# Laying a graph layer's edges out by their source's block of 128 nodes, so that 128x128 one-hots serve its sums and softmax

**Profiler page.** How to read it: one execution, slowest core, us unless ns; L and a number is a source line. 1 busy time by engine, 2 the same in 40 slices (tenths; PEclk the granted TensorE clock), 3 DMA queues, 4 the chain that set the end, 5 groups by cost and what they waited for, 6 DMA issues and landing times. The chain is left out here.

```text
span 1266.6 us, 16597 instructions
## 1 busy us (share of the span) xinstructions
PE 1060.9 (84%) x5289; PEld 869.6 (69%) x5289; DVE 889.9 (70%) x1704; ACT 640.0 (51%) x969; POOL 314.3 (25%) x269
## 2 busy tenths in 40 slices
PE   4949986699997888779798597479999999999864
PEld 3727765488885666668686475367888888888653
DVE  3548878988865656946774545438888888888656
ACT  4443321243432434644464252257888888888551
POOL 0017742155510000000000000255444444442010
PEclk9978995599998898899898797779999999999987
DMA  5084002144412006010003301374454444452100
GB/s 177 34 341 135 3 2 67 36 130 124 128 46 84 1 1 232 1 34 1 1 1 142 91 1 50 109 211 96 91 99 99 97 94 95 94 99 50 25 0 33
DMA packets 46566, 99.94 MB, mean 79 GB/s; under 512 B 14016, under 2 KB 14016, under 8 KB 45888
## 3 DMA queue, kind: packets, MB, share of 16 engines
q0 software_dynamic: 21504, 50.61, 18.0%
q1 hardware_dynamic: 22912, 44.66, 10.1%
q10 hardware_dynamic: 2112, 4.19, 0.9%
HBM read 86.87 MB, written 12.58 MB: 79 GB/s over the span
## 5 line engine op out<-in xcount | busy, mean ns | idle before, releaser
L182 PE MATMUL ps<-parts 128*128 128x512 f32 x792 | 197.6, 411 | 40.6 <-DVE parts L169 39.6
L182 PEld LDWEIGHTS ps<-parts 128*128 128x128 f32 x792 | 156.9, 200 | 80.9 <-DVE parts L169 27.7
L1443 POOL DMA_INDIRECT g<-xa_dram,src_i x64 | 70.7, 1105 | 567.7 <-POOLq L65 454.6
L1449 POOL DMA_INDIRECT g<-xb_dram,dst_i x64 | 100.8, 1576 | 56.8 <-DMA g<-xa_dram,src_i 47.0
L139 PE MATMUL ps<-W2h,hh 128*128 128x512 f32 x256 | 101.1, 395 | 4.6 <-DVE hl L1490 4.6
L1577 PE MATMUL ps<-oh,mh 128*128 128x512 f32 x256 | 99.8, 390 | 1.1 <-DVE ml L1509 1.1
L139 PE MATMUL ps<-W2l,hh 128*128 128x512 f32 x256 | 100.5, 393 | 0.0
L139 PE MATMUL ps<-W2h,hl 128*128 128x512 f32 x256 | 100.1, 391 | 0.0
L1577 PE MATMUL ps<-oh,ml 128*128 128x512 f32 x256 | 99.6, 389 | 0.0
L451 POOL DMA_INDIRECT wA<-v_dram,dst_i x64 | 71.4, 1116 | 111.8 <-DVE xT L536 94.9
L837 POOL DMA_INDIRECT sg<-s_dram,pair_i x64 | 64.1, 1001 | 108.0 <-DMA s_dram<-wB 88.8
(11 more groups left out here) (303 smaller groups left out, 2511.9 us busy)
## 6 DMA issues: line engine op xcount, KB each, us to landing
s_dram<-wB SPq DMA_DIRECT2D x4, 2048.0 KB, 6.8
wB<-in_L_gnn_W_dram SPq DMA_DIRECT2D x4, 2048.0 KB, 12.0
wA<-in_L_gnn_W_dram SPq DMA_DIRECT2D x3, 2048.0 KB, 11.3
wB<-in_L_gnn_W_dram SPq DMA_DIRECT2D x1, 4096.0 KB, 15.3
ea<-in_edge_attr_dram SPq DMA_DIRECT2D x1, 2048.0 KB, 11.0
wA<-in_L_gnn_Wfc_dram SPq DMA_DIRECT2D x1, 2048.0 KB, 20.0
wA<-in_L_gnn_Wq_dram ACTq DMA_DIRECT2D x1, 1024.0 KB, 5.6
wA<-in_L_gnn_Wk_dram ACTq DMA_DIRECT2D x1, 1024.0 KB, 11.2
```

What stands on the lines that cost most here:

```text
L182: m = pe.matmul(self.ps[:, bank + n, :], a[:, i % 2, 0, cols], b[:, i % 2, 1, :], start=first and j == 0, stop=last and j == 2)
L1443: pool.indirect_dma_start(g[:, b % 2, u, :], None, st["xa_dram"], Offset(ap=cx.src_i[:, tile:tile + 1], axis=0)).then_inc(s_a[(b % 2) * B ...
L1449: pool.indirect_dma_start(g[:, b % 2, u, :], None, st["xb_dram"], Offset(ap=cx.dst_i[:, tile:tile + 1], axis=0), compute_op=ALU.add).then_ ...
```

**Starting point.**

| what | value |
|---|---|
| median of 3 runs | 1269.39 us (1268.48 to 1270.88) |
| profiled execution | 1268.4 us |
| span of its profile | 1266.6 us |
| PE busy | 1060.9 us (84%) |
| DVE busy | 889.9 us (70%) |
| ACT busy | 640.0 us (51%) |
| POOL busy | 314.3 us (25%) |

**Reference program.**

```python
q = (z @ Wq + bq).reshape(L, H, D)      # L = 512, H = 8, D = 64; k and v likewise
scores = jnp.einsum('ehd,ehd->eh', q[row], k[col]) * scale + bias   # row = src, col = dst
m = jax.ops.segment_max(scores, row, num_segments=L)
p = jnp.exp(scores - m[row])
ssum = jax.ops.segment_sum(p, row, num_segments=L)
alpha = p / ssum[row]
out = jax.ops.segment_sum(alpha[:, :, None] * v[col], row, num_segments=L)
```

**Patch.**

`setup` is merged into `attention_scores`. There the edges are ranked by the block of 128 nodes that holds their src: masks, matmuls with a triangle and a prefix matrix, and small VectorE operations give each edge a slot, with each block padded to whole tiles, so that there are 68 tiles where there were 64. GpSimd scatters a row of 10 numbers for each edge (8 biases, src, dst) into a blank table in device memory, in 64 indirect transfers. `edge_sums` is gone; the new `attention_edges` reads the table back, and builds a 128x128 one-hot of the local src and a 128x512 one-hot of dst in bf16 for each tile. The tile's block is read into a register of TensorE with `value_load`, which picks the PSUM bank (68 reads in each of four loops). Each of the four matmuls over source blocks becomes one. The weighted sum multiplies plain f32 operands where it multiplied a high and a low part in fp32r. The loops are unrolled, and the ring of gathered rows of v has 12 buffers instead of 8.

```diff
+        order_pool(pool, order)
+        pool.iota(iota_i[:], pattern=[[1, N]], base=0, channel_multiplier=0).then_inc(s_iota, 1)
+        pool.memset(blank[:, :, 0:H0], -1e30).then_inc(s_blank_set, 1)
+        pool.memset(blank[:, :, H0:H0 + 1], -1.0).then_inc(s_blank_set, 1)
+        pool.memset(blank[:, :, H0 + 1:ROW], 0.0).then_inc(s_blank_set, 1)
+        pool.memset(cx.ident[:], 0.0).then_inc(s_ident, 1)
+        pool.memset(cx.half_pi[:], HALF_PI)
+        pool.wait_ge(s_ident, 1)
+        pool.affine_select(out=cx.ident[:], in_=cx.ident[:], compare_op=ALU.not_equal, fill=1.0, base=0,
+                           pattern=[[-1, P]], channel_multiplier=1).then_inc(s_ident, 1)
+        pool.wait_ge(s_col, 3)
+        pool.wait_ge(order.sem["row"], 1)
+        pool.wait_ge(st["s_blank"], 16)
+        for t in range(ET):
+            pool.indirect_dma_start(st["row_dram"], Offset(ap=row_i[:, t:t + 1], axis=0), rows_in[:, t, :], None
+                                    ).then_inc(st["s_scatter"], 16)
...
+        order_constants(dve, order)
+        dve.memset(cx.zero_r[:].bitcast(F32), 0.0)
+        dve.wait_ge(s_src, 16)
+        order_masks(dve, order, cx.src_i)
+        dve.tensor_copy(rows_in[:, :, H0], cx.src_i[:]).then_inc(s_col, 1)
+        order_counts(dve, cx, order)
+        dve.wait_ge(s_in, 16)
+        dve.tensor_copy(rows_in[:, :, H0 + 1], cx.dst_i[:]).then_inc(s_col, 1)
+        order_rows(dve, cx, order, row_i)
         dve.wait_ge(st["s_x0"], 16)
         dve.sem_inc(s_x, NT)
         norm_vector(dve, norm, cx.x, z, s_x)
+        dve.tensor_copy(cx.dst_f[:], cx.dst_i[:])
+        order_tiles(dve, order, st["tile_block"], st["tile_node"])
+        dve.wait_ge(s_iota, 1)
+        dve.tensor_copy(cx.iota_h[:], iota_i[:])
...
+        act.dma_start(cx.x[:], rows(io["x"])).then_inc(st["s_x0"], 16)
+        for i, name in ((2, "v"), (0, "q"), (1, "k"), (3, "o")):
+            act.dma_start(cx.wA[:, i], rows(io["L0_gnn_W" + name])).then_inc(st["s_w" + name], 16)
...
+        order_tensor(pe, cx, order)
+        pe.wait_ge(s_ident, 2)
         transposes(pe, cx, z, CT, norm.s_out, s_tr)
-        pe.wait_ge(s_row, ET // 4)
+        pe.wait_ge(order.sem["slot_b"], NT)
...
+    def block_of(pe, t):
+        return pe.value_load(tile_block[0:1, t:t + 1], min_val=0, max_val=NT - 1)
+    @block.sync
+    def _(sp):
+        sp.wait_ge(st["s_scatter"], 16 * ET)
+        sp.dma_start(rows_s[:], st["row_dram"].rearrange("(p t) f -> p t f", p=P)).then_inc(sem["rows"], 16)
+        for i in st["s_st"]:
+            sp.wait_ge(i, 16 * NT // 2)
+        sp.dma_start(ea, io["edge_attr_64"].rearrange("(p t) f -> p t f", p=P)).then_inc(sem["ea"], 16)
+        sp.wait_ge(sem["w"], 2)
+        sp.dma_start(cx.wB[:, 0:CT * HID].rearrange("p (k n) -> p k n", k=CT), rows(io["L0_gnn_W1"])
+                     ).then_inc(st["s_w1"], 16)
+        sp.dma_start(cx.wB[:, CT * HID:].rearrange("p (k n) -> p k n", k=HT), rows(io["L0_gnn_W2"])
+                     ).then_inc(st["s_w1"], 16)
 
     @block.gpsimd
     def _(pool):
-
-        for t in range(ET):
+        for i in st["s_st"]:
+            pool.wait_ge(i, 16 * NT // 2)
+        pool.wait_ge(sem["pair"], 1)
+        for t in range(ST):
+            pool.indirect_dma_start(s[:, t, :], None, st["s_dram"], Offset(ap=pair_i[:, t:t + 1], axis=0)
+                                    ).then_inc(st["s_sg"], 16)
...
             if t >= G:
                 pool.wait_ge(sem["pv"], t - G + 1)
-            pool.indirect_dma_start(vg[:, t % G, :], None, st["v_dram"], Offset(ap=cx.dst_i[:, t:t + 1], axis=0)
+            pool.indirect_dma_start(vg[:, t % G, :], None, st["v_dram"], Offset(ap=dst_s[:, t:t + 1], axis=0)
                                     ).then_inc(s_vg[t % G], 16)
...
+        src, dst = rows_s[:, :, H0], rows_s[:, :, H0 + 1]
+        dve.wait_ge(sem["rows"], 16)
+        dve.scalar_tensor_tensor(out=pair_f[:], in0=src, scalar=float(N), in1=dst, op0=ALU.mult, op1=ALU.add
+                                 ).then_inc(sem["pairf"], 1)
+        dve.wait_ge(sem["pairf"], 1)
+        dve.tensor_scalar(pair_i[:], pair_f[:], 0.0, None, ALU.max).then_inc(sem["pair"], 1)
+        dve.tensor_copy(dst_s[:], dst).then_inc(sem["dst"], 1)
+        dve.tensor_tensor(src_local[:], src, st["tile_node"][:], ALU.subtract).then_inc(sem["node"], 1)
+        dve.wait_ge(sem["node"], 1)
+        for t in range(ST):
+            dve.tensor_scalar(local[:, t, :], cx.iota_h[:, 0:P], src_local[:, t:t + 1], None, ALU.is_equal
+                              ).then_inc(sem["local"], 1)
+            if t >= R:
+                dve.wait_ge(sem["used_s"], t - R + 1)
+            dve.tensor_scalar(oh_b[:, t % R, :], cx.iota_h[:], rows_s[:, t, H0 + 1:H0 + 2], None, ALU.is_equal
+                              ).then_inc(sem["ohb"], 1)
+        for t in range(ET):
+            if t >= R:
+                dve.wait_ge(sem["used_e"], t - R + 1)
+            dve.tensor_scalar(oh_f[:, t % R, :], cx.iota_h[:], cx.dst_f[:, t:t + 1], None, ALU.is_equal
+                              ).then_inc(sem["ohf"], 1)
+            dve.wait_ge(sem["hi"], t + 1)
+            dve.tensor_tensor(ea_hl[:, t % R, 1, :], ea[:, t, :], ea_hl[:, t % R, 0, :].bitcast(F32), ALU.subtract
+                              ).then_inc(sem["lo"], 1)
+        dve.wait_ge(sem["eamm"], 1)
+        dve.tensor_copy(cx.ea_mean[:], ps[:, 4, :]).then_inc(sem["mean"], 1)
...
+        for g, tiles in enumerate(bound_tiles):
+            own = slice(tiles[0], tiles[-1] + 1)
+            edge = ps[:, 1 + g % 2, 0:len(tiles) * 2 * H0].rearrange("p (t k h) -> p t k h", k=2, h=H0)
+            dve.wait_ge(sem["back"], g + 1)
+            dve.tensor_tensor(diff[:, own], s[:, own], edge[:, :, 0, :], ALU.subtract).then_inc(sem["d2"], 1)
+            dve.wait_ge(sem["d2"], g + 1)
+            dve.tensor_tensor(s[:, own], diff[:, own], edge[:, :, 1, :], ALU.subtract).then_inc(sem["d3"], 1)
+        for t in range(ST):
+            if t % 32 == 0:
+                dve.wait_ge(sem["p"], t // 32 + 1)
+            dve.wait_ge(s_vg[t % G], 16 * (t // G + 1))
+            if t >= R:
+                dve.wait_ge(sem["used"], t - R + 1)
+            dve.tensor_tensor(pv[:, t % R, :].rearrange("p (h d) -> p h d", h=H0),
+                              vg[:, t % G, :].rearrange("p (h d) -> p h d", h=H0),
+                              p[:, t, :].unsqueeze(2).to_broadcast([P, H0, D0]), ALU.mult).then_inc(sem["pv"], 1)
...
+        for g in range(ST // Q):
+            act.wait_ge(sem["lT"], g + 1)
+            act.activation(localT[:, Q * g:Q * (g + 1), :].rearrange("p t e -> p (t e)"), ps[:, 5 + g % 2, :], ACT.Copy
+                           ).then_inc(sem["localT"], 1)
+        act.wait_ge(sem["cntmm"], 1)
+        for n in range(NT):
+            act.activation(cx.cnt[:, n, :], ps[:, n, :], ACT.Copy).then_inc(sem["cnt"], 1)
+        def transposed(t):
+            act.wait_ge(sem["tr"], t + 1)
+            act.activation(cx.eaT[:, t * P:(t + 1) * P], ps[:, 5 + t % 2, 0:P], ACT.Copy).then_inc(sem["eaT"], 1)
+        act.wait_ge(sem["ea"], 16)
+        for t in range(ET):
+            if t >= R:
+                act.wait_ge(sem["used_e"], t - R + 1)
+            act.activation(ea_hl[:, t % R, 0, :], ea[:, t, :], ACT.Copy).then_inc(sem["hi"], 1)
+            if t >= 1:
+                transposed(t - 1)
+        transposed(ET - 1)
...
+        for t in range(R):
+            act.activation(local_f[:, t, :], local[:, t, :], ACT.Copy).then_inc(sem["lf"], 1)
+        for g, tiles in enumerate(bound_tiles):
+            act.wait_ge(sem["d3"], g + 1)
+            act.activation(p[:, tiles[0]:tiles[-1] + 1], s[:, tiles[0]:tiles[-1] + 1], ACT.Exp).then_inc(sem["p"], 1)
+        for t in range(R, ST):
+            act.wait_ge(sem["used"], t - R + 1)
+            act.activation(local_f[:, t % R, :], local[:, t, :], ACT.Copy).then_inc(sem["lf"], 1)
...
+        for t in range(ST):
+            pe.wait_ge(sem["local"], t + 1)
+            if t % Q == 0 and t >= 2 * Q:
+                pe.wait_ge(sem["localT"], t // Q - 1)
+            m = pe.matmul(ps[:, 5 + t // Q % 2, t % Q * P:(t % Q + 1) * P], local[:, t, :], cx.ident_b[:],
+                          start=True, stop=True)
+            if t % Q == Q - 1:
+                m.then_inc(sem["lT"], 1)
+            of = block_of(pe, t)
+            pe.wait_ge(sem["ohb"], t + 1)
+            pe.matmul(ps[:, bass.ds(of, 1), :].rearrange("p o c -> p (o c)"), local[:, t, :], oh_b[:, t % R, :],
+                      start=False, stop=False).then_inc(sem["used_s"], 1)
+        for n in range(NT):
+            pe.matmul(ps[:, n, n * P:(n + 1) * P], cx.ident_b[:], cx.ident_b[:], start=False, stop=False)
+        for b in range(NT):
+            m = pe.matmul(ps[:, b, :], cx.zero_r[:, 0:P], cx.zero_r[:], start=False, stop=True)
+        m.then_inc(sem["cntmm"], 1)
+        pe.wait_ge(sem["localT"], ST // Q)
+        for t in range(ET):
```

(239 more changed lines are left out.)

295 lines of the change are left out of this document (60 added, 235 removed).

**After the run.** Slower: a run takes 3.2% more time than it did.

The kernel after takes 1311.26 us (median of 4 runs, 1307.5 to 1315.21), against 1270.14 us before: a ratio of 1.0319 with a 95% interval of 1.0296 to 1.0342. It is 41 us slower.

A forecast was written before the change was run, and what follows sets the result against it. It took TensorE as full in the sums and weighted sum, with VectorE's one-hots and small matmuls between: 1269 - 50 (weighted sum) - 21 (short loops) + 10 (later scores) + 20 (reads) = 1228 us, range 1185 to 1278 us.

The forecast's parts named there:

- The weighted sum: Last stage of the attention: one plain f32 matmul of 512 columns plus an 8-column one, 82 us for 135, saving 50 us.
- The price of a read: Reads into TensorE's register in the exponential sums and way back: 136 at 0.15 us each, adding 20 us.
- the case of 0.5 us or more: Rival: each register read costs that much, 136 reads add 68 us, time near 1280 us; chance of slower 0.20.
- the likeliest case: Reads at 0.15 us each, three times the 46 ns register operation, giving 1228 us; chance of faster 0.77.
- the count loop: Count stage before the edge scores: doesn't shrink; VectorE's one-hots there about 68 x 0.5 us.
- The two short loops without their reads: Exponential sums from 20 to about 11 us, way back from 26 to about 14 us: 21 us saved.
- The front: Start to complete scores: scatters end near 98 us, table read 6 us, gathers 88 us; about 197 against 187, 10 lost.
- Free reads: Whole kernel if register reads cost nothing: 1269 - 50 - 21 + 10 = 1208 us.

**Why the prediction was wrong.**

The main cause of the slowdown is the register read on TensorE. For each tile, its queue reads the tile's block from on-chip memory before the matmul whose bank it picks. With the blocks written in as constants and nothing else changed, the kernel took 1201.1 us in place of 1311.3 us, and so was 69 us faster than the 1270.3 us before. The constants fit these edges alone; that kernel prices the reads and can't take the change's place. These reads turn a gain into a loss of 41 us. The other new cost, the scatters, does not: with one plain store in their place and the reads kept, the kernel took 1285.2 us, still 15 us more than before.

- **The price of a read: the step that failed.** The prediction allowed 0.15 us for each read, three times a register operation of 46 ns, and 20 us for the 136 reads of the two loops with short matmuls (the exponential sums, and the way back of the bound to the edges). Measured, the exponential sums took 53.3 us with reads and 4.4 us without, (53.3 - 4.4)/68 = 0.72 us for a read; the way back took 52.7 us with reads and 2.7 us without. The term was nearly five times too small and held 99 us, not 20. The register operation was the wrong row to scale from: the load alone has a median of 299 ns, the arithmetic of the read another 151 ns, and the gaps between these steps add 0.2 us or more that no record names. The Trainium skill (DMA: Bandwidth & Descriptors, Latency and other measured facts) gives a floor of about 600 ns for a `tensor_load`. The trace's record of the load, 299 ns, is half of that, and for the load alone the measurement decides; the pace of the whole read, 0.66 us for a tile with its value unused, is near that figure. The prediction gave that floor and the 1290 us that follow from it, and then gave it little weight: the time was to be slower with a chance of only 0.20, for the case of 0.5 us or more, and the likeliest case was taken from a register operation that reads no memory.
- **Where reads hide.** A read costs nothing where a tile's matmuls last longer: the weighted sum, at 1.2 us of matmuls for each tile, took 81 us with reads and 81.9 us without. In the count loop it did cost. The loop took 53.3 us with reads and 31.4 us without, where the prediction had 34 us, and the scores were complete at 217.4 and 205.4 us. Only 12 of these 22 us reach the scores, since without reads the gathers of the scores end last and VectorE waits 14 us for them.
- **The weighted sum: right in total.** It was to fall to 82 us, 0.92 us for the 512-column f32 matmul of a tile and 0.3 us for the 8-column one, and took 81, where 135 us stood before. The parts came out otherwise: the 512-column matmul was busy for 76.8/68 = 1.13 us a tile, and the 8-column one in part overlapped it. Four fp32r matmuls with the high part and four with the low part became one f32 matmul that leaves two records (136 for 68 tiles).
- **The two short loops without their reads: right in direction, too cautious.** They were to take about 11 and 14 us, the latter with the bound's small operations. Without reads they took 4.4 us and, with these operations, 7.5 us: 13 us less in all.
- **The front: the mechanism right, 20 us too small.** The prediction lost 10 us until the scores are at hand; the profile shows 29. Of the missing part, 12 us are reads in the count loop (217.4 against 205.4 us with constants). The other 8 us stem from the scatters and the way to their table: they were to end near 98 us and ended at 105.7 us, since the first one had to wait for the blank table until 22.1 us, and the barrier and the reading back took 9 us where 6 were allowed. That alone is 11 us. A slip of 5 us in the prediction hid part of it: 98 us of scatters, 6 us of reading and 88 us of gathers make 192 us, where it wrote 197. With one plain store in place of the 64 scatters the kernel took 1285.2 us, 26 us less. A scatter has a median of 0.96 us and a pace of (104.8 - 22.1)/63 = 1.31 us. The Trainium skill (DMA: Bandwidth & Descriptors, Latency and other measured facts) puts the first byte of a transfer from GpSimd at about 1 us, for the work of writing its descriptors; the 0.96 us for which a scatter holds GpSimd are near it, though no record shows the first byte itself.
- **Free reads: close in part by luck.** The prediction's sum was 1208 us if reads cost nothing; the kernel with constants took 1201.1 us. The 7 us between them are what is left of misses that cancel. Against the kernel before, the scores came 17 us later where 10 were forecast, the two short loops saved 36 us where 21 were, and the weighted sum 53 us where 50 were.

Of the span's 46.9 us, 7.6 lie behind layer 0's attention, where the code is the same: 890.5 us after against 882.9 us before. The stretch took 882.8 us with constants, 888.8 us with the reads kept and their values unused, 885.5 us with the plain store, and 888.2 us with constants and the plain store together, the fastest kernel of all. So it follows neither the reads nor the scatters. In its second 100 us, TensorE's granted clock was 0.93 or 0.94 in the three profiles with 882.8 to 885.5 us and 0.88 or 0.89 in the three with 888.2 to 890.5 us. Why the clock differed there stays open.

**What to carry to other kernels.**

A register read from on-chip memory, put into a compute engine's queue, costs the queue some 0.7 us here. It was free behind 1.2 us of matmuls for each read, and took over ten times as long as the work beside it where a tile needed 0.06 us. So count such reads for each loop and compare them with the work between them. Where the address is known when the program is built, write it in, as the run with constants did. Reading a value once and using it in several loops may help too; no run tried it. And an operation that has no row in the profile is to be priced by what it does (a load from memory), not by the cheapest row of the same engine.

**What the runs showed of the hardware that was not expected.**

- The granted clock of the count loop went with the reads: 0.50 over its 53.3 us in the kernel after, 0.77 with the reads kept and their values unused, and 0.94 with constants, though in all three TensorE had been idle for 29 to 34 us shortly before it. Its 512-column bf16 matmul took 606 ns at 0.50 and 409 ns on average with constants. So a part of the 22 us that this loop lost may be the lower clock; no run separates the two.
- A matmul whose PSUM bank (in the exponential sums) or operand column (in the way back) comes from a register costs 0.11 us more of queue time than one with a constant (0.77 against 0.66 us for a tile, with the same read ahead of it). A register operation of 46 ns at the matmul's own line is part of that.
- Matmuls of 16 bf16 columns with new weights each time ran at 2.7/68 = 0.04 us each with constants, at a granted clock of 0.50.
